# Causal attention on one core: which engine adds up the running sums of the probabilities

## The edit

GpSimd adds all four heads; VectorE adds none, and its semaphore goes. GpSimd's adds of a tile come head by head, before those of the next tile. What is added, and the ring of probabilities, stay.

```diff
-    POOL_HEADS = GH - 1
...
-        def add_up(eng, s, k, j):
+        def add_up(pool, s, k, j):
             ch, kt = TILES[k]
             if kt == 0:
                 return
-            mine, done = (POOL_HEADS, pool_added) if j < POOL_HEADS else (GH - POOL_HEADS, dve_added)
...
             def sum_up(w, bank, s, ch):
-                pe.wait_ge(pool_added, added(s, ENDS[ch], POOL_HEADS))
-                pe.wait_ge(dve_added, added(s, ENDS[ch], GH - POOL_HEADS))
+                pe.wait_ge(pool_added, added(s, ENDS[ch]))
...
-                    for j in range(POOL_HEADS if causal else 0):
+                    for j in range(GH if causal else 0):
                         add_up(pool, s, k, j)
...
                         last = k - NP + (TILES[k - NP][1] == 0)
-                        wait_from(act, pool_added, added(s, last, POOL_HEADS))
-                        wait_from(act, dve_added, added(s, last, GH - POOL_HEADS))
+                        wait_from(act, pool_added, added(s, last))
...
-            def add_before(s, k, has_prev):
-                for j in range(POOL_HEADS, GH):
-                    if k > 0:
-                        add_up(dve, s, k - 1, j)
-                    elif has_prev:
-                        add_up(dve, s - 1, NCT - 1, j)
...
-                    for at, (n, kind, what) in enumerate(uses[k]):
-                        if causal and at == len(uses[k]) // 2:
-                            add_before(s, k, has_prev)
+                    for n, kind, what in uses[k]:
```

More of the change, by code:

```diff
@@ L467, in attend, with added @@
     ADDED = [sum(kt > 0 for _, kt in TILES[:k + 1]) for k in range(NCT)]
-    def added(s, k, heads):
-        return heads * (s * ADDED[-1] + (ADDED[k] if k >= 0 else ADDED[k + NCT] - ADDED[-1]))
+    def added(s, k):
+        return GH * (s * ADDED[-1] + (ADDED[k] if k >= 0 else ADDED[k + NCT] - ADDED[-1]))
     room = np.cumsum([0] + [2 * HALF - (max(0, (kt - 4 * ch) * P) if causal else 0) for ch, kt in TILES[:SPAN]])
@@ L557, in attend @@
         pool_added = sem("pool_added")
-        dve_added = sem("dve_added")
         den_ready = sem("den_ready")
@@ L578, in add_up @@
                 return
-            mine, done = (POOL_HEADS, pool_added) if j < POOL_HEADS else (GH - POOL_HEADS, dve_added)
             lo = first_col(ch, kt)
-            eng.wait_ge(exp_done, s * GH * NCT + GH * k + j + 1)
-            wait_from(eng, done, added(s, k, mine) - 2 * mine + j % mine + 1)
+            pool.wait_ge(exp_done, s * GH * NCT + GH * k + j + 1)
+            wait_from(pool, pool_added, added(s, k) - 2 * GH + j + 1)
             so_far = sums[:, ch, j, :]
             if kt == 1:
-                wait_from(eng, den_ready, (s - 1) * NC + ch + 1)
+                wait_from(pool, den_ready, (s - 1) * NC + ch + 1)
                 so_far = probs[:, (k - 1) % NP, j, :]
                 if lo > 0:
[L590 to L594, removed]
+                    pool.tensor_tensor(sums[:, ch, j, 0:lo].rearrange("p (n r) -> p n r", r=R),
+                                       so_far[:, 0:lo].rearrange("p (n r) -> p n r", r=R),
+                                       c["ones"][:, :].unsqueeze(1).to_broadcast([P, lo // R, R]), ALU.mult)
+            pool.tensor_tensor(sums[:, ch, j, lo:HALF], so_far[:, lo:HALF], probs[:, k % NP, j, lo:HALF],
+                               ALU.add).then_inc(pool_added, 1)
         def first_col(ch, k):
@@ L958, in step @@
                             divide(base + n, bank, s - what, rnd, what)
-                    if causal and not uses[k]:
-                        add_before(s, k, has_prev)
             dve.memset(part_max[:, :, :, :], -3e38).then_inc(filled, 1)
@@ L973, in _ @@
             if causal:
-                for j in range(POOL_HEADS, GH):
-                    add_up(dve, s, NCT - 1, j)
                 take_sum(base, base % NW, s, 1)
```

## The program it belongs to

```python
attn = jnp.einsum('bqhd,bkhd->bhqk', q_blhd, k_blhd) / jnp.sqrt(HD)
mask = (jnp.arange(l)[None, :] <= jnp.arange(l)[:, None])[None, None]
attn = jax.nn.softmax(jnp.where(mask, attn, neg_inf), axis=-1)
y_blhd = jnp.einsum('bhqk,bkhd->bqhd', attn, v_blhd)
...
x = x + _layernorm(_L0_attn_ref(_layernorm(x)))   # first part: causal attention
x = x + _layernorm(_L0_ffn_ref(_layernorm(x)))    # second part: attention again, and experts
```

## The kernel as it stood

| | before |
|---|---|
| time, median of 3 runs | 2507.05 us |
| span of the profiled execution | 2500.3 us |
| TensorE matmul busy | 2251.1 us (90%) |
| VectorE busy | 1644.8 us (66%) |
| ScalarE busy | 1248.9 us (50%) |
| GpSimd busy | 597.7 us (24%) |
| GpSimd adds of the sums, the largest group, 384 of them | 375.5 us |
| VectorE adds of the sums, the same group, 128 of them | 121.8 us |

### Profiler output for the unedited kernel

How to read it: one execution, slowest core, us unless ns; L and a number is a source line. 1 busy time by engine, 2 the same in 40 slices (tenths; PEclk the granted TensorE clock), 3 DMA queues, 4 the chain that set the end, 5 groups by cost and what they waited for, 6 DMA issues and landing times. The chain is left out here.

```text
span 2500.3 us, 44151 instructions
## 1 busy us (share of the span) xinstructions
PE 2251.1 (90%) x13136; PEld 1398.2 (56%) x13136; DVE 1644.8 (66%) x3593; ACT 1248.9 (50%) x2333; POOL 597.7 (24%) x616
## 2 busy tenths in 40 slices
PE   5659999989999975659999999999999879999998
PEld 3235555555555535425555555555555369998997
DVE  3468886877868835768777777777777223444443
ACT  2215554544545540125666566666666635555554
POOL 0006775866767770110000000000000000000000
PEclk8759998999989977758999999999999979999999
DMA  6751131131113004740111101011100120011100
GB/s 184 243 135 43 48 78 45 48 81 45 48 50 77 14 19 174 285 131 5 42 39 35 31 31 35 31 49 34 35 31 10 39 90 22 31 35 35 31 9 14
DMA packets 66698, 153.92 MB, mean 62 GB/s; under 512 B 8508, under 2 KB 26052, under 8 KB 65924
## 3 DMA queue, kind: packets, MB, share of 16 engines
q1 hardware_dynamic: 66440, 150.75, 20.4%
HBM read 87.54 MB, written 62.91 MB: 60 GB/s over the span
## 5 line engine op out<-in xcount | busy, mean ns | idle before, releaser
L893 DVE TENSOR_REDUCE f_part_max<-f_ps_w 128x1 f32<-128x512 f32 x1024 | 633.5, 682 | 165.0 <-PE f_ps_w L693 165.0
L872 ACT ACTIVATE f_probs<-f_ps_s 128x512 f32<-128x512 f32 x1024 | 535.6, 603 | 311.9 <-PE f_ps_s L746 309.1
L872 ACT ACTIVATE a_probs<-a_ps_s 128x512 f32<-128x512 f32 (+3 forms) x768 | 352.7, 491 | 393.2 <-PE a_ps_s L748 247.2
L893 DVE TENSOR_REDUCE a_part_max<-a_ps_w 128x1 f32<-128x512 f32 (+3 forms) x768 | 386.4, 549 | 131.2 <-PE a_ps_w L695 104.3
L693 PE MATMUL f_ps_w<-f_many,f_one 96*128 96x512 f32 x1024 | 425.2, 433 | 26.5 <-DMA f_many<-k2h 26.5
L746 PE MATMUL f_ps_s<-f_one,f_many 100*128 100x512 f32 x1024 | 423.9, 426 | 5.6 <-issue 4.8
L593 POOL TENSOR_TENSOR a_sums<-a_sums,a_probs 128x512 f32<-128x512 f32 (+3 forms) x384 | 375.5, 1009 | 29.7 <-ACT a_probs L872 29.0
L746 PEld LDWEIGHTS f_ps_s<-f_one,f_many 100*128 100x128 f32 x1024 | 191.5, 191 | 251.1 <-ACT f_probs L872 138.4
L746 PE MATMUL a_ps_s<-a_many,a_one 97*128 97x512 f32 (+3 forms) x768 | 312.4, 427 | 17.1 <-issue 11.4
L693 PE MATMUL a_ps_w<-a_one,a_many 96*128 96x512 f32 (+3 forms) x768 | 297.8, 427 | 31.1 <-DMA a_one<-k1h 20.8
L766 PE MATMUL f_ps_o<-f_probs,f_v 128*32 128x512 f32 x2048 | 273.6, 606 | 0.5 <-ACT f_probs L872 0.5
(11 more groups left out here) (184 smaller groups left out, 2264.5 us busy)
## 6 DMA issues: line engine op xcount, KB each, us to landing
a_many<-q1h SPq DMA_DIRECT2D x32, 512.0 KB, 6.7
q1h<-q_hi SPq DMA_DIRECT2D x16, 512.0 KB, 2.7
q1l<-q_lo SPq DMA_DIRECT2D x16, 512.0 KB, 4.0
a_many<-q1l SPq DMA_DIRECT2D x16, 512.0 KB, 8.6
y<-a_y SPq DMA_DIRECT2D x32, 256.0 KB, 2.0
m_y<-y SPq DMA_DIRECT2D x4, 2048.0 KB, 8.0
v<-m_v_ext SPq DMA_DIRECT2D x4, 2048.0 KB, 8.2
f_v<-v SPq DMA_DIRECT2D x16, 512.0 KB, 3.4
```

The costliest lines, as they stand in the source:

```text
L872: nc.scalar.activation(probs[:, k % NP, j, lo:HALF], ps_s[:, (GH * k + j) % NS, lo:HALF], ACT.Exp, scale=scale).then_inc(exp_done, 1)
L893: dve.reduce_max(part_max[:, i, j, kk:kk + 1], ps_w[:, bank, 0:width], AX.X).then_inc(work_free, 1)
```

## On the chip

Run time went up by 3.7%.

The kernel takes 2594.32 us (median of 4 runs, 2591.87 to 2609.29) against 2505.88 us before: a ratio of 1.0369, with a 95% interval of 1.0334 to 1.0405. It is 3.7% slower.

What follows compares the result with a forecast made beforehand. GpSimd was to bound the causal attention at about 42.3 us a step, saving 1.7 over nearly 16 steps: 2507 - 27 + 4 = 2484 us, with 2462 to 2522 us as the range.

Steps and rivals of the forecast that it cites:

- The load of GpSimd: Causal attention: GpSimd adding all four heads needs (31.4 - 2.5) x 4/3 + 2.1 = 40.6 us a step.
- The hindrance between the two engines: Causal attention: overlapping adds of VectorE slow GpSimd's by up to 0.44 us each; without them GpSimd saves 2.5 us a step.
- GpSimd becomes the bound: Causal attention: VectorE loses about 9 us, GpSimd at 40.6 us sets the pace, and a step takes about 42.3 us.
- GpSimd's own waits of 8.5 us a step: Causal attention: GpSimd, lagging, finds probabilities and inverses ready; of 8.5 us of waits, 1 to 2 us stay.
- forecast step: Causal attention: a step of about 42.3 us against 44.06, saving 1.7 us in each of nearly 16 steps.
- likeliest case: Whole kernel: the attention saves about 27 us, TensorE's longer wait for the last adds costs 4, giving 2484 us.
- strongest way to the other side: Causal attention: GpSimd keeps present rates, needs 44.0 us, waits 1.5 more; step 45.5 us, kernel about 2530 us.

## Afterwards

### Why the prediction was wrong

**The main cause.** The spread is GpSimd's job of about 1 us that widens the inverted denominators of a chunk of queries for TensorE. GpSimd's program has it behind the adds, and the change put one more add per tile ahead of the first chunk's spread. The spread came about 4 us after the inverse was ready (533.95 against 529.81 us in one step), and TensorE idled for 2.7 to 3.0 us in each of the 14 steps that have a step ahead of them, waiting for it. In 12 of these 14 its granted clock then went from 1.00 to 0.50, from 2.4 to 1.2 GHz, for stretches of about 4 to 34 us. With nothing changed but transposes in that gap whose results are not used, the kernel took 2524.5 us in place of 2594.3; with the spread moved ahead of three adds it took 2484.3 us, and the kernel before 2500.0 in the same comparison. The other way round, the old division of the adds with the spread made later, and twice over, took 2648.2 us.

In whole times, then, the halved clock costs 69.8 us (2594.3 - 2524.5), the wait without it 40.2 (2524.5 - 2484.3), and the rest gives back 15.7 (2500.0 - 2484.3). The 2594.3 is from another comparison, in which the kernel before took 2505.9, so the first of these is good to some 6 us. The traces of the causal attention alone put more on the clock: it took 758.7 us before, 849.8 with the change, 769.8 with the gap filled and 742.3 with the spread moved ahead. That is 80 us for the clock and 28 for the wait, and 16 back. That the moved adds by themselves give these 16 is argued, not shown: the old division with the spread moved ahead was not run, but in its trace TensorE waited for a spread only once, for 0.7 us, from 200 to 900 us, so there was little to gain by it.

The Trainium skill, TensorE: Matmul & The Clock Gate, section "HAM oscillation — how this bites in real kernels", describes a loop in which TensorE's wait in each round, there for a transfer, puts it back to the lower clock, so that the price is paid in every round. The trace agrees: a gap of 3.02 us, then clock 0.50 from 639 to 669 us. Not every gap did it: one of 3.03 us, in the step from 529.36, left the clock at 1.00.

**The load of GpSimd was right.** I reckoned 40.6 us a step for four heads; it measured 40.0.

**The hindrance between the two engines was right.** I had one head's adds fall from 10.5 us a step (31.4 / 3) to 9.6; they fell to 9.5 ((40.0 - 2.1) / 4). GpSimd's adds of 512 columns onto a sum took 1428 ns on average while VectorE added too, and 1271 ns alone. The Trainium skill, SBUF — State Buffer, section "SBUF: two separate sides", says that GpSimd and VectorE, the latter with two inputs in SBUF, lock a pair of ports against each other. The trace of the kernel before agrees, down to whole instructions taking turns:

```profile
496.46 1.28 POOL L593 TENSOR_TENSOR a_sums<-a_sums,a_probs 128x512 f32<-128x512 f32 x1
496.62 1.66 DVE L593 TENSOR_TENSOR a_sums<-a_sums,a_probs 128x512 f32<-128x512 f32 x1
496.46 2.96 POOL L593 TENSOR_TENSOR a_sums<-a_sums,a_probs 128x512 f32<-128x512 f32 x2
```

The first line is one add of GpSimd, the last is the same one with the next. VectorE's add ends at 498.28, about 0.55 us after GpSimd's first one, and GpSimd's second one at 499.42, 1.14 us after VectorE's. All 48 adds of VectorE of this shape began during one of GpSimd's and ended 0.55 us after it, though they lasted anything from 0.87 to 1.72 us. So GpSimd's next add lasts 0.44 us longer, as I had counted, and VectorE pays as well.

**"GpSimd becomes the bound" was the step that failed.** I took the loop for one in which the most loaded engine sets the pace, forecast a step of 42.3 us, and counted GpSimd's own waits of 8.5 us a step as what was to be gained. What waits behind a lagging GpSimd I put at nothing. The 14 steps took 52.6 us on average, against 46.9 before. One of GpSimd's waits did shrink: that for the inverse fell from 37.2 us to 2.8 between 200 and 900 us, while its waits for probabilities stayed (159.8 and 168.9). But the wait for the inverse had been TensorE's margin. While GpSimd stood idle until the inverse came, the spread followed at once; now GpSimd is busy and the same dependence is paid by TensorE. In the undisturbed steps GpSimd still waits 4.8 us for probabilities, and the step takes 44.9 us, where I had 42.3. With the spread moved forward a step takes 42.6, so that the forecast step was within reach. That this kernel's 2484.3 us is also the time that I forecast is partly luck: it gains 15.7 us, where I had reckoned with 23.

**The clock had no term in the sum.** Neither the likeliest case nor the strongest way to the other side, GpSimd at its old rates with 2530 us, held a gap of TensorE. The trace of before had the warning: the spread ended at 496.50 us and TensorE took it at 496.75, a margin of 0.25 us, with three more adds of about 1.3 us to be put into the queue between the two spreads of a step. And its three slow steps, of about 56 us, showed what can follow when TensorE stands idle: a gap of 3.8 us from 403.6 us, for one, and then clock 0.50 until 429, so that the steps' mean clock was 0.79 to 0.85.

### What to carry to other kernels

When work is added to an engine that has room, look at each short job in its queue that another engine waits for in order, and measure its margin; busy shares don't show it. Put such a job where its input becomes ready, not behind the round's long work. A gap of TensorE is to be priced with the clock behind it: here, in steps with a wait of some 3 us alike, the lower clock cost up to 14.5 us more (59.4 against 44.9).

### What was not expected of the hardware

After gaps of nearly the same length the stretch at clock 0.50 differed widely: behind a gap at 323 us the clock was back at 1.00 by 329, behind the one at 637 only by 670, and behind the one at 532 it never fell. In the kernel before, the clock fell to 0.50 for about 4 us at 285 and at 620 us, where TensorE had stood idle for only 0.5 us; no run here shows why. And filling a gap with 24 transposes of 128 columns (2.79 us), work that is thrown away, made the kernel 2.7% faster (2524.5 against 2594.3 us).
